# Choosing two of eight experts with max and max_index, and a new order of VectorE's work where attention hands over to the experts

### What does this kernel compute?

```python
x = x + conv(_gn(x))                       # 16 images of 16x16 tokens, 192 channels; 3x3 DCT blocks, gelu
t = tokens(x)
t = t + attn(_ln_t(t))                     # LN, silu(W_hidden) -> v, gate; A = relu(q k / 256)**2; (A v)*gate; W_out
t = t + ffn(_ln_t(t))

def ffn(x):                                # 8 experts, 192 -> 768 -> 192, top 2
    router_logits = einsum('th,eh->te', xf, Wr)
    topk_vals, topk_idx = jax.lax.top_k(router_logits, 2)
    routing_weights = softmax(topk_vals)
    h = gelu(einsum('th,efh->etf', xf, Wi) + bi)
    expert_out = einsum('etf,ehf->eth', h, Wo) + bo
    gathered = take_along_axis(expert_out, topk_idx, axis=1)
    return einsum('tk,tkh->th', routing_weights, gathered)
```

### What does the change do?

The ranking of the eight logits by comparing all pairs (`above`, `equal`, `rank`) and the recovery of the two highest logits (`weigh`) are replaced by VectorE's `max` (the eight values in order) and `max_index` (their places); the difference of the two highest is then one subtraction. In the step of the last image, tile 0's weight split stands ahead of its row split and of the gated product, and `scale_tokens` of the image before stands ahead of tile 1's two splits. In the expert steps both long tables are computed in step 2, behind tile 3's splits and ahead of tile 1's output, and they are stored in step 3 ahead of tile 2's output.

```diff
             def choose(r):
-                shape = (P, HALVES, EXPERTS, EXPERTS)
-                other = logits[:, :, :].unsqueeze(2).broadcast_to(shape)
-                own = logits[:, :, :].unsqueeze(3).broadcast_to(shape)
-                dve.tensor_tensor(above[:, :, :, :], other, own, ALU.is_gt)
-                chain.link(dve.tensor_tensor(equal[:, :, :, :], other, own, ALU.is_equal))
...
-                chain.link(dve.tensor_tensor(equal[:, :, :, :], equal[:, :, :, :], lower, ALU.mult))
-                chain.link(dve.tensor_tensor(above[:, :, :, :], above[:, :, :, :], equal[:, :, :, :], ALU.add))
-                chain.link(dve.tensor_reduce(rank[:, :, :], above[:, :, :, :], AX.X, ALU.add))
...
-                chain.link(dve.tensor_tensor(chosen[:, :, :], ranks, K("choice").unsqueeze(2).broadcast_to(pairs),
-                                             ALU.is_equal))
+                for t in range(HALVES):
+                    dve.max(sorted_logits[:, t, :], logits[:, t, :])
+                dve.drain()
+                for t in range(HALVES):
+                    last = dve.max_index(sorted_experts[:, t, :], sorted_logits[:, t, :], logits[:, t, :])
+                chain.mark(last)
+                dve.tensor_tensor(diff[:, :], sorted_logits[:, :, 0], sorted_logits[:, :, 1], ALU.subtract)
+                chain.wait()
...
+                chain.link(dve.tensor_tensor(chosen[:, :, :].rearrange("p c (t e) -> p c t e", e=EXPERTS), numbers,
+                                             first_two, ALU.is_equal))
...
-            def weigh(r):
...
-                chain.link(dve.tensor_tensor(picked[:, :, :], chosen[:, :, :], both, ALU.mult))
-                chain.link(dve.tensor_reduce(top[:, :, :], picked[:, :, :].rearrange(
-                    "p c (t e) -> p c t e", e=EXPERTS), AX.X, ALU.add))
-                chain.mark(dve.tensor_tensor(diff[:, :], top[:, 0, :], top[:, 1, :], ALU.subtract))
...
@@ attn_step, VectorE
                 if last_image(i):
+                    weights_low(0, 0)
                     rows_low(0, 0)
...
-                if last_image(i):
-                    weights_low(0, 0)
-                    rows_low(1, 1)
-                    weights_low(1, 1)
                 if last_image(r):
                     weights_low(2, 0)
                     rows_low(2, 0)
                 if not absent(r):
-                    weigh(r)
                     scale_tokens(r)
+                if last_image(i):
+                    rows_low(1, 1)
+                    weights_low(1, 1)
@@ moe_step, VectorE
+                if isinstance(j, int) and j == 2:
+                    count_tiles(list_at[:, :], list_first[:, :], P, FIRST_TILES, TWO)
+                    list_tiles(list_first[:, :], TWO, 1)
+                    after_pairs(single_first[:, :], list_first[:, :], PAIRS)
+                    count_tiles(list_at[:, :], single_first[:, :], 0, 0, P)
+                    list_tiles(single_first[:, :], P, 2)
+                if isinstance(j, int) and j == 3:
+                    dve.wait_ge(table_ps, 2)
+                    store_table(1, FIRST_TILES, PAIRS, FIRST_TILES)
+                    store_table(2, PAIRS, MOE_TILES, 0)
                 if not absent(j - 1, MOE_TILES):
...
-                if isinstance(j, int) and j == 1:
-                    count_tiles(list_at[:, :], list_first[:, :], P, FIRST_TILES, TWO)
-                    list_tiles(list_first[:, :], TWO, 1)
-                    after_pairs(single_first[:, :], list_first[:, :], PAIRS)
-                if isinstance(j, int) and j == 2:
-                    count_tiles(list_at[:, :], single_first[:, :], 0, 0, P)
-                    list_tiles(single_first[:, :], P, 2)
-                if isinstance(j, int) and j == 3:
-                    dve.wait_ge(table_ps, 2)
-                    store_table(1, FIRST_TILES, PAIRS, FIRST_TILES)
-                    store_table(2, PAIRS, MOE_TILES, 0)
```

More of the change, by code:

```diff
@@ L76 @@
 _WIDTHS = [("ident", P), ("ones", P), ("before", P), ("fwd0", 2 * FCH), ("fwd1", 2 * FCH),
-           ("inv0a", P), ("inv0b", P), ("inv1b", P), ("inv1c", P), ("lower", EXPERTS * EXPERTS),
+           ("inv0a", P), ("inv0b", P), ("inv1b", P), ("inv1c", P), ("expert_no", EXPERTS),
            ("list_base", EXPERTS), ("tile_rows", TOKENS // P), ("pair_rows", MAX_PAIRS), ("tile_no", 1),
            ("tile_at", 1), ("pair_at", 1),
-           ("ids", HALVES), ("pad_id", 1), ("choice", 2), ("bias_rows", KBB)]
+           ("ids", HALVES), ("pad_id", 1), ("bias_rows", KBB)]
 CONST_AT, CONST_W = {}, 0
@@ L121, in shape_constants @@
     every = np.ones((P, 1))
-    put("lower", every * np.tril(np.ones((EXPERTS, EXPERTS)), -1).reshape(1, -1))
+    put("expert_no", every * np.arange(EXPERTS)[None])
     put("list_base", every * (np.arange(EXPERTS) * REGION)[None])
@@ L130, in shape_constants @@
     put("pad_id", TOKENS + np.arange(P)[:, None])
-    put("choice", every * np.arange(2)[None])
     put("bias_rows", np.isin(np.arange(KBB), (BIAS_HI, BIAS_LO))[None].astype(np.float32))
@@ L295, in build @@
         logits = sb("logits", [P, HALVES, EXPERTS])
-        above = sb("above", [P, HALVES, EXPERTS, EXPERTS])
-        equal = sb("equal", [P, HALVES, EXPERTS, EXPERTS])
-        rank = sb("rank", [P, HALVES, EXPERTS])
+        sorted_logits = sb("sorted_logits", [P, HALVES, EXPERTS])
+        sorted_experts = sb("sorted_experts", [P, HALVES, EXPERTS], mybir.dt.uint32)
         chosen = sb("chosen", [P, 2, HALVES * EXPERTS])
@@ L302, in build @@
         picked = sb("picked", [P, 2, HALVES * EXPERTS])
-        top = sb("top", [P, 2, HALVES])
         diff = sb("diff", [P, HALVES])
@@ L1070, in choose @@
             def choose(r):
-                shape = (P, HALVES, EXPERTS, EXPERTS)
-                other = logits[:, :, :].unsqueeze(2).broadcast_to(shape)
-                own = logits[:, :, :].unsqueeze(3).broadcast_to(shape)
-                dve.tensor_tensor(above[:, :, :, :], other, own, ALU.is_gt)
-                chain.link(dve.tensor_tensor(equal[:, :, :, :], other, own, ALU.is_equal))
-                lower = K("lower").rearrange("p (a b) -> p a b", b=EXPERTS).unsqueeze(1).broadcast_to(shape)
-                chain.link(dve.tensor_tensor(equal[:, :, :, :], equal[:, :, :, :], lower, ALU.mult))
-                chain.link(dve.tensor_tensor(above[:, :, :, :], above[:, :, :, :], equal[:, :, :, :], ALU.add))
-                chain.link(dve.tensor_reduce(rank[:, :, :], above[:, :, :, :], AX.X, ALU.add))
-                pairs = (P, 2, HALVES * EXPERTS)
-                ranks = rank[:, :, :].rearrange("p t e -> p (t e)").unsqueeze(1).broadcast_to(pairs)
-                chain.link(dve.tensor_tensor(chosen[:, :, :], ranks, K("choice").unsqueeze(2).broadcast_to(pairs),
-                                             ALU.is_equal))
+                for t in range(HALVES):
[6 more added lines that the diff above has]
+                chain.wait()
+                four = (P, 2, HALVES, EXPERTS)
+                first_two = sorted_experts[:, :, 0:2].rearrange("p t c -> p c t").unsqueeze(3).broadcast_to(four)
+                numbers = K("expert_no").unsqueeze(1).unsqueeze(1).broadcast_to(four)
+                chain.link(dve.tensor_tensor(chosen[:, :, :].rearrange("p c (t e) -> p c t e", e=EXPERTS), numbers,
+                                             first_two, ALU.is_equal))
                 by_expert = chosen[:, :, :].rearrange("p c (t e) -> p e c t", e=EXPERTS)
@@ L1088, in choose @@
                 dve.tensor_tensor(in_first[:, :], chosen[:, 0, 0:EXPERTS], chosen[:, 1, 0:EXPERTS], ALU.add)
-            def weigh(r):
-                both = logits[:, :, :].rearrange("p t e -> p (t e)").unsqueeze(1).broadcast_to(
-                    (P, 2, HALVES * EXPERTS))
-                chain.link(dve.tensor_tensor(picked[:, :, :], chosen[:, :, :], both, ALU.mult))
-                chain.link(dve.tensor_reduce(top[:, :, :], picked[:, :, :].rearrange(
-                    "p c (t e) -> p c t e", e=EXPERTS), AX.X, ALU.add))
-                chain.mark(dve.tensor_tensor(diff[:, :], top[:, 0, :], top[:, 1, :], ALU.subtract))
             def count(r):
@@ L1192, in logits_of_tokens @@
                 for t in range(HALVES):
-                    last = dve.scalar_tensor_tensor(logits[:, t, :], r_sum, mean_left[:, t:t + 1], both_parts[:, t, :],
-                                                    ALU.mult, ALU.add)
-                chain.link(last)
+                    dve.scalar_tensor_tensor(logits[:, t, :], r_sum, mean_left[:, t:t + 1], both_parts[:, t, :],
+                                             ALU.mult, ALU.add)
+                dve.drain()
             def scale_tokens(r):
@@ L1292, in _ @@
             dve.wait_ge(ld_rest, 16)
-            pipeline(dve, attn_step, **ATTN, chain=chain, per=15)
+            pipeline(dve, attn_step, **ATTN, chain=chain, per=8)
             dve.tensor_copy(list_end[:, :], list_at[:, :]).then_inc(ends_done, 1)
```

### What does the profiler show before the change?

One profiled execution on the slowest core, in us unless ns is written; L12 is line 12 of the kernel. 1 busy time (PEld: TensorE's weight loads), 2 busy tenths in 40 slices (PEclk: granted clock), 3 DMA queues, 4 the chain that ended last, 5 costly groups with the idle time before them and its releaser, 6 DMA issues. The chain is left out here.

```text
span 619.9 us, 14388 instructions
## 1 busy us (share of the span) xinstructions
PE 579.5 (93%) x3844; PEld 545.4 (88%) x3845; DVE 419.1 (68%) x1532; ACT 333.7 (54%) x722; POOL 264.4 (43%) x314
## 2 busy tenths in 40 slices
PE   3999999889999999989789899999999999999992
PEld 2898898778888888878689899999999999999992
DVE  4678888588888888899875455555555555555650
ACT  1532232656677677646562655555555555556650
POOL 3323222114565656555355444444444444444432
PEclk9899999999999999989999999999999999999998
DMA  8960000401111112112223333333333333333221
GB/s 294 407 274 1 0 0 2 172 13 40 59 58 51 64 38 70 46 42 87 67 83 47 58 53 51 50 48 49 52 51 51 51 51 51 45 38 40 40 27 20
DMA packets 31832, 42.48 MB, mean 69 GB/s; under 512 B 4596, under 2 KB 27797, under 8 KB 31670
## 3 DMA queue, kind: packets, MB, share of 16 engines
q0 software_dynamic: 13488, 13.74, 14.3%
q1 hardware_dynamic: 18196, 28.19, 13.9%
q10 hardware_dynamic: 114, 0.15, 0.1%
HBM read 24.49 MB, written 17.57 MB: 68 GB/s over the span
## 5 line engine op out<-in xcount | busy, mean ns | idle before, releaser
L809 ACT ACTIVATE hT<-ps,b_i_sb 128x256 f32<-128x256 f32 (+1 forms) x240 | 94.6, 448 | 114.4 <-PE ps L1340 114.4
L1340 PE MATMUL ps<-w_o_sb,hT 128*128 x852 | 147.0, 329 | 0.9 <-DVE const L1311 0.9
L1340 PEld LDWEIGHTS ps<-w_o_sb,hT 128*128 128x128 f32 x852 | 139.2, 192 | 1.4 <-issue 1.4
L695 POOL DMA_INDIRECT out_rows<-const,y_id x71 | 116.6, 1643 | 41.9 <-POOL y_id L691 29.4
L1340 PE MATMUL ps<-n_hi,we_hi 128*128 128x256 f32 (+1 forms) x468 | 125.4, 291 | 0.0
L1340 PE MATMUL ps<-n_hi,we_lo 128*128 128x256 f32 (+1 forms) x468 | 93.4, 281 | 0.0
L1340 PEld LDWEIGHTS ps<-n_hi,we_hi 128*128 128x128 f32 x468 | 89.5, 191 | 0.0
L1223 DVE TENSOR_TENSOR we_lo<-we_all,we_hi 128x768 fp32r<-128x768 f32 x80 | 73.5, 960 | 23.1 <-issue 22.6
L1340 PEld LDWEIGHTS ps<-n_hi,we_lo 128*128 128x128 f32 x468 | 72.3, 191 | 0.0
L790 ACT ACTIVATE we_hi<-we_all 128x768 fp32r x80 | 63.4, 848 | 7.6 <-PE ps L1340 6.8
L1311 DVE TENSOR_TENSOR const<-ps,b_o_sb 128x384 f32<-128x384 f32 (+1 forms) x40 | 20.5, 513 | 69.0 <-DMA out_rows<-const,y_id 52.0
(11 more groups left out here) (242 smaller groups left out, 1180.3 us busy)
## 6 DMA issues: line engine op xcount, KB each, us to landing
we_all<-in_w_i SPq DMA_DIRECT2D x8, 768.0 KB, 12.7
conv_only<-lists SPq DMA_DIRECT2D x31, 194.0 KB, 2.8
w_o_sb<-in_w_o SPq DMA_DIRECT2D x8, 576.0 KB, 18.4
out_rows<-X SPq DMA_DIRECT2D x16, 192.0 KB, 1.9
X<-in_x SPq DMA_DIRECT2D x1, 1536.0 KB, 10.3
out_rows<-const,y_id POOLq DMA_INDIRECT x71, 3.6
conv_only<-lists SPq DMA_DIRECT2D x9, 97.0 KB, 2.3
we_all<-in_w_hid SPq DMA_DIRECT2D x1, 776.0 KB, 6.3
```

What stands on the lines that cost most here:

```text
L695: pool.indirect_dma_start(out=out, out_offset=bass.IndirectOffsetOnAxis(ap=y_id[:, odd, t:t + 1], axis=0), in_=y_sb[:, odd, t, :], in_offs ...
L809: last = act.activation(hT[:, odd, f, 0:n].unsqueeze(1), ps_h[:, b, c, 0:n].unsqueeze(1), ACT.Gelu, bias=b_i_sb[:, ds(e * FCHUNKS + f, 1)])
L1340: return pe.matmul(dst, lhsT, rhs, start=start, stop=stop)
```

### What were the times without the change?

| what | before |
|---|---|
| TensorE busy | 579.5 us, 93% |
| VectorE busy | 419.1 us, 68% |
| ScalarE busy | 333.7 us, 54% |
| GpSimd busy | 264.4 us, 43% |
| one half of a weight split (`weights_low`), 128x768 | 960 ns, 80 of them |
| PEclk, in tenths, in 40 slices | 9899999999999999989789999999999999999998 |

### Did it help?

The kernel now needs 1.5% less time.

The changed kernel took 612.61 us (median of 4 runs, 610.98 to 614.02) against 619.75 us for the kernel before, a ratio of 0.985 (0.9817 to 0.9882). Timed again beside its parts it came to 610.13 us against 622.93 us, 0.9799 (0.9753 to 0.9844).

The account below looks back on a forecast made before the run. TensorE, busy 40.00 of 40 us, was taken to bound attention, so gains came only at the hand-over to the experts: 3 - 1 + 2.6 - 1.5 + 2 = 5.1 us, plus about 1 us of clock, giving 614.8 us, range 611 to 619.

Parts of the forecast that it names:

- the term that was set at zero: Attention images: about 2 us less VectorE work per image gains nothing, because VectorE is not what they wait for.
- to gain 3 us and to lose 1: Last image: TensorE's 3.2 us wait for the first gelu closes (3 us); tile 0's earlier weight split costs about 1 us.
- 2.6 - 1.5 + 2 = 3.1 us: Expert steps: tile 3's copy wait closes (2.6), tile 1's output and tile 4's copy come later (1.5), tile 5 loads in time (2).
- About 1 us was set down for it: Hand-over to the experts, where the clock had fallen to 0.86 and 0.83: about 1 us of clock comes back.
- its last three terms: Hand-over to the experts: last image's order (3 - 1), long tables (2.6 - 1.5 + 2) and about 1 us of clock.

### Why the gain was larger than forecast

**The main cause, and the step that failed.** The forecast said that the new way of choosing experts gives nothing, since in attention TensorE is busy 40.00 of 40 us and VectorE isn't what the images wait for. With only that part of the change, the kernel took 616.23 us against 622.93 us (0.9868), more than half of the 12.8 us that the whole change gained beside it. The statement was true of the steady images: eleven of them take 118.25 us before and 118.09 us after. It was wrong of the two steps in which VectorE also makes the table for the first tiles, about 3.4 us of work (263.5 to 264.7 and 275.7 to 277.9 us in the trace before). Those two steps went from 25.8 to 21.3 us, in every kernel that had the new choice in them and no work added (21.30 us in eight traces, two of them of the changed kernel), and the new choice in images 11 to 15 alone took 614.95 us against 623.16 us (0.989). The 4.5 us there are the term that was set at zero.

**What the 4.5 us are made of.** The old choice left VectorE late in these two steps, and there it ran into two operations of GpSimd. `in_first` took 1.63 us instead of 0.16 us, `chosen` an image later 1.62 us instead of 0.19 us, 2.9 us more in all, and TensorE stood still for 1.66 us until the operations behind the first of them were done. All four traces in which the two steps take 25.6 to 25.9 us have two such holds, the eight with 21.30 us have none, and the changed kernel with four comparisons more per image has one and takes 23.13 us. That the new choice takes the 4.5 us away is shown by the kernels that have it alone or in the last images alone; that it does so by leading VectorE past GpSimd's operations is read from the traces and wasn't tested by moving GpSimd's work. The clock isn't it: it fell to 0.83 in that stretch before, and with the long tables alone it stayed at 1.00 and the steps took 25.63 us.

**Why the trace before could have told this.** VectorE's busy share of 35.5 us in 40 was taken for slack. But in the kernel before it waited for no other engine from 165 to 245 us, by the list of its waits. Four more comparisons per image, 0.9 us, made the kernel before slower (625.26 us against 621.12 us, 0.24 us per steady image), while in the changed kernel they cost the steady images nothing, since VectorE waits 1.5 us per image for ScalarE there. The 0.65 us that the kernel before did have to spare stood mostly in a busy row: the product of `chosen` and `logits` took 758 ns in the mean, held up by GpSimd, and 255 ns when the added work had delayed it. The first table is 3.4 us of such added work in two steps. The rows of the stretch from 270 to 280 us, TensorE busy 7.97 us and the clock at 0.83 in the trace before, showed the loss, and the forecast has no line of that stretch.

**The order in the last image.** It was forecast to gain 3 us and to lose 1. Alone it gained 0.6 us from the tanh of image 11 to the output of tile 4, once the clock is set equal (621.72 us against 622.93 us by whole runs, 0.9982, 0.9951 to 1.0013, which shows no gain either). The wait for the first gelu did go, all 3.2 us of it. But tile 0's weight split ahead of the gated product cost more than forecast: it took 3.34 us instead of 1.82 us, beside GpSimd's operations on SBUF tensors, and the wait for the gated product grew from 1.1 to 3.5 us, by 2.4 us and not by 1. With the new choice, which makes VectorE earlier, that wait is 2.6 us.

**The long tables.** Forecast 2.6 - 1.5 + 2 = 3.1 us; alone they gained 3.7 us by the trace (621.12 us against 622.93 us, 0.9976, 0.9938 to 1.0014, by whole runs). The old waits for the copies of tiles 3 and 5 went as forecast. The new wait, for tile 4's copy behind both tables and tile 1's output, is 2.7 us and not 1.5 us. With that copy ahead of tile 1's output the waits for copies are 0.9 us in all, and the stretch up to tile 4's output is 3.1 us shorter.

**The clock.** About 1 us was set down for it. Behind 300 us the trace before has two falls (0.86 and 0.97, then 0.83 of stretches of 10 us: 3.4 us together), the two traces after one each (1.7 us), so 1.7 us came back. But a kernel with the code and the waits of before from image 11 on had one fall less too, so this part changes from run to run.

**The sum.** From image 11 to tile 4 the change took 10.4 us away: 4.6 us by the choice, 0.6 by the order, 3.7 by the tables and 1.7 of clock (10.6 us). The forecast had 0, 2, 3.1 and 1, and 6 us in all. That its last three terms come to 6.0 us in the traces as well is luck: the order brought 1.4 us less, the tables and the clock 1.3 us more. Another 0.9 us lie in the later tiles, for a reason that stays open (below). In the first timing only 7.1 us showed and in the second 12.8 us; the convolution ahead of all this varied by 5 us between two traces of the same changed kernel (147.5 and 142.3 us), and behind it both are 11.4 to 11.5 us shorter than the trace before. So the first timing fell near the forecast by the scatter of whole runs.

### What carries over to other kernels?

An engine's slack is the time that it waits for others, not the complement of its busy share; and a busy row can hold a wait too, so compare it with the shortest of its kind. VectorE, busy 89% and in no listed wait for another engine, had room for 0.65 us per image, and most of that stood in a row that GpSimd held up. Where two engines are both nearly full, look for the steps in which one of them has extra work, since it is there that making it lighter pays. And when an operation is moved, see what the engine that shares SBUF with it does at the new place, whether the hold falls on the next operation, and whether the gap that is closed reappears at the next thing that this engine must deliver.

### What did the runs show of the hardware that wasn't expected?

- VectorE's operations with two SBUF inputs stretch until GpSimd's are done. The product of `chosen` and `logits` took 0.76 us at 206.12 in the kernel before, ending at 206.88, when GpSimd's sum of X and the bias (205.82 to 206.81) was over; at 302.36, without GpSimd, it took 0.19 us. The weight split took 3.34 us beside two such operations and 1.82 us alone. Where it was moved out of their way, they held a subtraction for 1.64 us that takes 0.14 us elsewhere. The Trainium skill, "SBUF — State Buffer", section "SBUF: two separate sides", says that a VectorE operation with two SBUF inputs and a GpSimd operation that reads SBUF exclude each other for a whole instruction; the trace agrees. So the number that a busy row gives can hold a wait: the end of the weighing seems to save 0.76 us by its row, but the stretch falls on the next operation (0.62 us for the first operation of the scale after, where 0.16 us is usual).
- The same gap of TensorE was followed by a lower clock in one trace and not in another. A gap of 2.6 us for tile 3's copy was followed by 0.83 of a stretch of 10 us before, and by 1.00 with the new choice in images 0 to 10 alone, 1.9 us apart at output 4. A gap of 1.7 us at 270 us was followed by 0.83 before and by 1.00 with the long tables alone. A gap of 3.6 us was followed by 0.66, while the gap of 2.6 us ahead of the last image's output product was followed by 1.00 in both traces of the changed kernel.
- The steady expert tile takes 7.93 us in the kernels with the old choice and 7.89 us in those with the new, though its code is the same; from output 4 to the end that is 262.2 against 261.3 us. Kernels that hold both choices come to 261.6 us, and the spare buffer of the kernels with more work changes nothing. The lighter choice doesn't run at that time. No experiment was made on where the difference comes from (the place of buffers in SBUF or of the code are two guesses).
